# Feed-forward stages with a new order on every engine, and the token buffer's constants written by VectorE

### Which function is being tuned?

```python
# _L0_ffn_ref
gf = _global_net(x.mean(axis=1, keepdims=True), ...)      # 128 -> 64 -> 32 -> 1, once
out = x
for _ in range(NUM_CYCLES):                               # 3
    tf = _coupling_net(out, ...)                          # 128 -> 128 -> 64 -> 32 -> 1, gelu, then sigmoid
    combined = 0.7 * gf + 0.3 * tf
    coupling = BASE_COUPLING + adaptive_range * (combined - 0.5) * 2.0
    out = out + coupling * _twist(out)

# reference
x = x + 0.5 * _L0_ffn_ref(_layernorm(x), ...)
x = x + _L0_attn_ref(_layernorm(x), w_qkv, w_out)
x = x + 0.5 * _L0_ffn_ref(_layernorm(x), ...)
```

### Which lines change?

- The zeros and ones of `tok` are written by VectorE ahead of its wait for x, no longer by GpSimd behind the constants of `vst`.
- In the first cycle of each stage TensorE does both first layers, then the global net's layers and the products of `both` one at a time between the layers of the two halves; the last layer of half 1 stands behind all four products of `both`.
- In the second stage the transposes of both halves come ahead of both first layers, with 3 and 4 warm matmuls instead of 5 and 6; ScalarE takes its work in the order that answers to this.
- In the later cycles the transposes of half 0 follow the last layer of half 1 at once, and the warm matmuls are 6, 3, 2, 3, 7 instead of 3, 4 (cycle 2 only), 3, 2, 3, 4.
- VectorE moves both `keep_u` behind both `next_z` of the first cycle; in the first stage the layer norm's last steps for half 0 are mixed with the end of half 1, and the small addition that gives `var` is a function of its own (`variance`).

```diff
-START_WARM = 5, 6
-CYCLE_WARM = 3, 4, 3, 2, 3, 4
+START_WARM = 3, 4
+CYCLE_WARM = 6, 3, 2, 3, 7
 
@@ gpsimd, attention_constants
-                by_column = tok[:].rearrange("p e n t h c -> p (e n t h) c")
-                nc.gpsimd.memset(by_column[:, :, MAX_COL:HC], 0.0).then_inc(s("tok_ready"), 1)
-                pool.wait_ge(s("tok_ready"), 1)
-                nc.gpsimd.memset(by_column[:, PAIRS * T * 2:, MAX_COL:MAX_COL + 2], 1.0).then_inc(s("tok_ready"), 1)
 
@@ vector
                 last.then_inc(s(f"ln_mv{a}"), 1)
+
+            def variance(call, a):
                 dve.wait_ge(s(f"ln_mv{a}"), call + 1)
                 nc.vector.tensor_scalar(var[:, tiles(a)], mv[:, tiles(a), 1], EPS, None, ALU.add)\
                     .then_inc(s(f"ln_var{a}"), 1)
@@ vector, feed_forward
                 dve.wait_ge(s("s0_done"), n + 1)
                 coupling(n, 0, 0)
                 next_z(n, 0, 0)
-                keep_u(n, 0)
                 take_z(n, 1)
                 coupling(n, 0, 1)
                 next_z(n, 0, 1)
-                next_u(n, 0)
-                keep_u(n, 1)
-                next_u(n, 1)
+                for a in range(2):
+                    keep_u(n, a)
+                    next_u(n, a)
...
-                for a in range(2):
-                    coupling(n, 2, a)
-                    finish(n, a)
-                    if n == 0:
-                        dve.wait_ge(s(f"y_done{a}"), HALF_T)
-                        moments(1, a, xs[1])
+                coupling(n, 2, 0)
+                finish(n, 0)
+                if n == 0:
+                    dve.wait_ge(s("y_done0"), HALF_T)
+                    token_stats(1, 0, xs[1])
+                coupling(n, 2, 1)
+                if n == 0:
+                    aggregate(1, 0)
+                finish(n, 1)
+                if n == 0:
+                    variance(1, 0)
+                    dve.wait_ge(s("y_done1"), HALF_T)
+                    moments(1, 1, xs[1])
 
             nc.vector.memset(h3[64:65].rearrange("p a c -> p (a c)"), 1.0).then_inc(s("weights_ready"), 1)
+            by_column = tok[:].rearrange("p e n t h c -> p (e n t h) c")
+            nc.vector.memset(by_column[:, :, MAX_COL:HC], 0.0).then_inc(s("tok_ready"), 1)
+            dve.wait_ge(s("tok_ready"), 1)
+            nc.vector.memset(by_column[:, PAIRS * T * 2:, MAX_COL:MAX_COL + 2], 1.0).then_inc(s("tok_ready"), 1)
             for a in range(2):
                 dve.wait_ge(s(f"x_in{a}"), 16)
                 moments(0, a, xs[0])
@@ scalar, feed_forward
-                take_xT(2 * n, 0)
+                for a in range(2):
+                    take_xT(2 * n, a)
                 if n == 0:
-                    take_xT(2 * n, 1)
                     act.wait_ge(s("weights_ready"), 2)
                     act.wait_ge(s("small_in"), 16)
-                    gelu1(first, 0)
-                else:
-                    gelu1(first, 0)
-                    take_xT(2 * n, 1)
-                gelu1(first, 1)
+                for a in range(2):
+                    gelu1(first, a)
+                global1(n)
                 gelu2(first, 0)
-                global1(n)
+                if n:
+                    global2(n)
                 gelu2(first, 1)
+                if n == 0:
+                    global2(n)
                 gelu3(first, 0)
-                global2(n)
+                global3(n)
                 tanh(first, 0)
-                global3(n)
                 gelu3(first, 1)
                 tanh(first, 1)
@@ tensor, feed_forward
                 transpose_x(2 * n, 0)
                 if n:
                     keep_warm(START_WARM[0], P)
-                    layer1(n, 0)
-                    transpose_x(2 * n, 1)
+                transpose_x(2 * n, 1)
+                if n:
                     keep_warm(START_WARM[1], P)
-                else:
-                    transpose_x(2 * n, 1)
-                    layer1(n, 0)
-                layer1(n, 1)
+                for a in range(2):
+                    layer1(n, a)
                 if n == 0:
                     pe.wait_ge(s("rest_in"), 16)
+                global1(n)
                 layer2(first, 0)
-                global1(n)
+                both(n, 0, 0)
                 layer2(first, 1)
+                global2(n)
                 layer3(first, 0)
-                global2(n)
-                both(n, 0, 0)
+                both(n, 0, 1)
+                global3(n)
+                layer3(first, 1)
                 layer4(first, 0)
-                global3(n)
-                both(n, 0, 1)
-                layer3(first, 1)
                 both(n, 1, 0)
+                both(n, 1, 1)
                 layer4(first, 1)
                 fill = CYCLE_WARM
                 for c in range(1, CYCLES):
                     it = first + c
-
-                    keep_warm(fill[0], P)
                     for k in range(HALF_T):
                         turn_z(n, c, 0, k)
-                    if c > 1:
-                        keep_warm(fill[1], P)
-                    else:
-                        both(n, 1, 1)
+                    keep_warm(fill[0], P)
                     layer2(it, 0)
                     for k in range(HALF_T):
                         turn_z(n, c, 1, k)
-                    keep_warm(fill[2], P)
+                    keep_warm(fill[1], P)
                     layer3(it, 0)
                     layer2(it, 1)
+                    keep_warm(fill[2], P)
+                    layer4(it, 0)
                     keep_warm(fill[3], P)
-                    layer4(it, 0)
+                    layer3(it, 1)
                     keep_warm(fill[4], P)
-                    layer3(it, 1)
-                    keep_warm(fill[5], P)
                     layer4(it, 1)
```

More of the change, by code:

```diff
@@ L391, in moments @@
                 aggregate(call, a)
+                variance(call, a)
             def normalise(call, a, src):
@@ L566, in _ @@
             aggregate(2, 0)
+            variance(2, 0)
             residual(1)
@@ L570, in _ @@
             aggregate(2, 1)
+            variance(2, 1)
             for a in range(2):
```

### What does the profiler show before the change?

The page is one execution under the profiler, slowest core; times in us unless marked ns, Lnnn a source line. Parts: engine busy times, 40 slices in busy tenths (PEclk is TensorE's granted clock), DMA queues, the critical chain, the costliest instruction groups (busy, mean ns, idle before and its releaser), DMA issues.

```text
span 113.8 us, 2038 instructions; the slowest of 8 cores (113.2 to 113.8 us)
## 1 busy us (share of the span) xinstructions
PE 100.1 (88%) x739; PEld 47.9 (42%) x739; DVE 75.4 (66%) x182; ACT 71.5 (63%) x158; POOL 47.5 (42%) x94
## 2 busy tenths in 40 slices
PE   6978988986979598999899999999999987998880
PEld 2235646634923333432223322213445645755650
DVE  0581686395649979998998989692413484178652
ACT  4127355662184389999999998999977304635550
POOL 8971298942059999930101010100000045068970
PEclk9999999999999999999999999999999999999998
DMA  2942000000000000000000000000000000000002
GB/s 72 158 116 87 0 0 6 0 3 0 0 3 3 0 0 6 0 0 0 0 6 0 0 0 0 6 0 0 0 0 0 6 0 0 0 0 0 9 0 92
DMA packets 1018, 1.63 MB, mean 14 GB/s; under 512 B 112, under 2 KB 752, under 8 KB 1008
## 3 DMA queue, kind: packets, MB, share of 16 engines
q1 hardware_dynamic: 720, 0.99, 3.3%
q10 hardware_dynamic: 288, 0.51, 1.9%
HBM read 1.23 MB, written 0.26 MB: 13 GB/s over the span
## 4 chain that ended last, share of the span: by engine, by line
PE 48%; DVE 17%; ACT 14%; POOL 9%; DMA 5%; issue 4%; SPq 0%; DVEq 0%; POOLq 0%; ACTq 0%
PE ps L932 11%; DVE nmax L526 6%; ACT probs L698 6%; PE ps L916 6%; DMA smalls<-small 5%; PE ps L744 4%; PE ps L721 4%; PE ps L894 3%; PE ps L757 3%; PE ps L867 3%; PE ps L751 3%; PE ps L737 2%; PE ps L762 2%; PE ps L731 2%; DVE stats L377 2%
## 5 line engine op out<-in xcount | busy, mean ns | idle before, releaser
L526 DVE TENSOR_REDUCE nmax<-ps 128x2 f32<-128x1024 f32 x32 | 37.5, 1218 | 4.0 <-PE ps L894 4.0
L698 ACT ACTIVATE probs<-ps 128x512 f32<-128x512 f32 x64 | 33.6, 612 | 3.0 <-PE ps L916 2.8
L721 PE MATMUL ps<-warm 128*128 128x128 bf16 (+1 forms) x139 | 26.6, 310 | 1.1 <-POOL warm L278 1.1
L916 PE MATMUL ps<-qmst,qkst 64*128 64x512 bf16 x64 | 17.5, 381 | 0.7 <-ACT qmst L581 0.2
L932 PE MATMUL ps<-probs,vst 128*32 128x512 f32 (+1 forms) x160 | 16.9, 516 | 0.2
L721 PEld LDWEIGHTS ps<-warm 128*128 128x128 bf16 x139 | 12.1, 108 | 9.8 <-issue 4.2
L894 PE MATMUL ps<-qkst 64*128 64x512 bf16 x64 | 13.3, 382 | 0.8 <-DVE qkst L517 0.6
L283 POOL TENSOR_TENSOR rstd<-var,minus_half 128x2 f32<-128x2 f32 x6 | 4.2, 707 | 22.5 <-DVE var L386 22.4
L916 PEld LDWEIGHTS ps<-qmst,qkst 64*128 64x128 bf16 x64 | 5.0, 93 | 13.9 <-ACT probs L698 10.4
L867 PE MATMUL ps<-ident_bf,tok 128*128 128x128 bf16 x96 | 8.1, 220 | 2.4 <-POOL tok L255 1.5
L364 POOL CAST tok<-nmax 128x8 bf16<-128x8 f32 x4 | 0.9, 218 | 20.6 <-DVE nmax L526 20.6
(11 more groups left out here) (102 smaller groups left out, 154.4 us busy)
## 6 DMA issues: line engine op xcount, KB each, us to landing
larges<-large SPq DMA_DIRECT2D x1, 384.0 KB, 3.0
smalls<-small ACTq DMA_DIRECT2D x1, 369.0 KB, 6.0
out<-x SPq DMA_DIRECT2D x2, 128.0 KB, 1.7
smalls<-small SPq DMA_DIRECT2D x1, 196.0 KB, 5.7
x<-x ACTq DMA_DIRECT2D x1, 128.0 KB, 3.4
x<-x SPq DMA_DIRECT2D x1, 128.0 KB, 3.2
```

What stands on the lines that cost most here:

```text
L526: nc.vector.tensor_reduce(nmax[:, p, lt], ps[:, bank:bank + 2, :], AX_X, ALU.max, negate=True).then_inc(s("s_used"), 1)
L698: nc.scalar.activation(probs[:, of % SLOTS, S * at:S * at + S], ps[:, bank, :], ACT.Exp, scale=SCALE)\
L721: nc.tensor.matmul(ps[:, bank, 0:columns], warm[:, 0:P], warm[:, 0:columns], start=True, stop=True)
L916: last = nc.tensor.matmul(ps[:, bank, :], qkst[rows, p, 1, P * at:P * at + P], qmst[rows, p, :], start=True, stop=True)
```

### What were the times without the change?

| what | value |
|---|---|
| median of three runs | 115.65 us (115.52 to 115.69) |
| the profiled execution | 115.62 us, span 113.8 us |
| granted TensorE clock, eight cores | 0.989 to 1.000 |
| PE busy | 100.1 us (88%) |
| DVE busy | 75.4 us (66%) |
| ACT busy | 71.5 us (63%) |
| POOL busy | 47.5 us (42%) |
| first feed-forward stage, in the timeline | 6.9 to 25 us |
| second feed-forward stage, in the timeline | 93 to 112 us |

### What was expected?

The prediction took GpSimd's chain to bound the gain in both feed-forward stages: 0.5 us in the second plus 0.2 us in the first make 0.7 us, so 115.65 - 0.7 = 114.95 us, range 114.3 to 115.7 us.

### Did it help?

Run time went down by 1.2%.

The changed kernel takes 114.22 us (median of 4 runs), against 115.67 us for the kernel before in the same comparison: 1.45 us less, a ratio of 0.9876 with a 95% interval of 0.9841 to 0.9912. It is faster, as forecast, but by twice the forecast 0.7 us, and the time lies just under the stated range.

The account below looks back on a forecast made before the run.

Parts of the forecast that it names:

- The start gives nothing: Kernel start: VectorE's zeros take some 2.2 us, ending before x; first transposes wait for weights until 6.93 us; no gain.
- Half 1's first-layer products reach VectorE earlier and TensorE turns (transposes) its z 0.3 to 0.4 us earlier: Second stage, first cycle: half 1 gets its products earlier; its turn moves from 102.80 us to 102.4 to 102.5 us.
- Half 0's third layer behind that turn: Second stage, TensorE's queue: half 0's third layer, behind half 1's turn, gains about 0.3 us.
- Half 0 turns its z 0.2 to 0.5 us later: First cycle: half 1's last layer waits for both its products, each about 0.7 us, delaying half 0's turn 0.2 to 0.5 us.
- The last tanh comes 0.7 us earlier: End of second stage: the last tanh could move from 110.63 us to about 109.9 us.
- The later cycles' adjoining transposes: Last cycle of the second stage: adjoining transposes add some 0.3 us of gain.
- GpSimd caps the second stage at 0.5 us: Second stage: GpSimd limits the gain to 0.25 us of idle plus about 0.25 us from an earlier start, 0.5 us.
- The end of the first stage hangs on GpSimd: First stage: first coupling hardly moves; gain is at most GpSimd's 0.26 us of idle, say 0.2 us.
- The way to a slower kernel: Both stages: products ahead of last layer and half 0's turn cost 0.3 us each, unrecovered: 116.25 us; chance of slower 0.13.

### Why the prediction had the right side and half the size

The kernel takes 115.67 us before the change and 114.22 us after it. The main cause of the 1.45 us is the new order of the first cycle in both feed-forward stages: with that cycle alone put back (and with it the place of the transposes at the start of the second stage) the kernel took 115.22 us, 1.0 us more than with the change, 0.82 us of it in the second stage and 0.17 us in the first. Which piece of the new order gives how much wasn't separated by runs. The second part is the end of the first stage on VectorE, 0.36 us in the traces. The remaining 0.15 us of the second stage are what the new later cycles gave beside the old first cycle (18.13 against 18.28 us). The prediction summed 0.5 us for the second stage and 0.2 us for the first; they gave 0.97 and 0.53 us.

**The start gives nothing: right.** The zeros and ones moved to VectorE, which is done with them at 2.6 us while x comes at 3.75 us, and TensorE waits for the weights until 7.00 us. With them back on GpSimd the first coupling came at 13.18 us, as with the change. The size of the memset was off: 2.2 us was said for 2048 columns of zeros, worked out from a memset of 256 float32 columns in 0.27 us, and they took 0.91 us, issued as 1024 columns of uint32. The Trainium skill, VectorE: DVE Perf Modes, section "Zero memsets can be issued as uint32 (trn2)", says that a memset of zeros over bf16 can be issued with half the elements; this trace agrees on the form (1024 for 2048 columns).

**Half 1's first-layer products reach VectorE earlier and TensorE turns (transposes) its z 0.3 to 0.4 us earlier: right in kind, half the size.** Counted from the first normalisation of the second stage, TensorE turned half 1 at 10.00 us before and at 9.25 us after, 0.75 us earlier. Part of it is that the first coupling itself came 0.26 us earlier, which the prediction counted for GpSimd but not for this turn. Before, that coupling stood on VectorE behind its work on a product of `both` (99.76 us) and behind the global net's `s0` (99.97 us), although its tanh had long been over (98.98 against 100.22 us); after, both are done first and the coupling waits only for the tanh. The other part, 0.49 us, is that both products of half 1 now stand ahead of its last layer: before, its coupling waited on VectorE for the second one, which TensorE started at 101.31 us. Half 0's third layer behind that turn, for which 0.3 us was forecast, came 0.90 us earlier.

**Half 0 turns its z 0.2 to 0.5 us later: wrong.** Counted in the same way it came at 8.15 us before and at 7.82 us after. The last layer of half 1 stands ahead of it on TensorE in both kernels, and it came no later with both products ahead of it (7.75 us before, 7.67 us after, counted in the same way): before, it waited for half 1's third layer and its gelu, which now come earlier, and the two products took 1.11 us together instead of 0.7 us each. After, it started at 100.00 us, when half 0's z was being written, so it held the turn up hardly at all.

**The last tanh comes 0.7 us earlier: mis-sized.** From the stage's first normalisation it started 17.83 us before and 16.79 us after, 1.04 us earlier. The later cycles' adjoining transposes, for which 0.3 us was said, aren't what was missing: with only the later cycles put back the kernel took 114.39 us, at most some 0.15 us more. The missing part is the first cycle's, as in the step on half 1.

**GpSimd caps the second stage at 0.5 us: the step that failed.** The prediction took the way that GpSimd could move as the bound of the whole stage. But in the kernel before, GpSimd wasn't what ended it: the last coupling started at 110.82 us, right behind the last tanh, which was over at 110.79 us, and it did so too when a memset of 0.60 us in the kernel before made GpSimd's chain end 0.14 us later (115.34 us beside 115.39 us). TensorE and ScalarE were about 0.3 us behind GpSimd's chain. So the stage gained first that lag, and with it all of GpSimd's own advance: 0.26 us from the first coupling, 0.29 us of idle time that went away, and 0.1 us because a pair of GpSimd's multiplications took 0.96 instead of 1.06 us, which is luck, as the prediction had nothing of it: on the one core where it took 1.08 us the stage was 0.13 us longer. Together the last of these multiplications began 0.66 us earlier in the stage. Half 1's final update began 1.79 us behind that before and 1.48 us after: the 0.31 us are the lag, and 0.66 + 0.31 = 0.97 us. Only after the change does GpSimd bound the stage: the chain of waits is GpSimd's alone from 99.79 to 108.09 us.

**The end of the first stage hangs on GpSimd: the other step that failed.** What GpSimd's idle time was to give came about as forecast, 0.17 us against 0.2 us on the slowest core (0.29 us on six others, where that pair of multiplications took 0.96 or 0.97 us in this stage too, instead of the slowest core's 1.08 us), but the order on VectorE was put at nothing. GpSimd had its last operand ready at 23.24 us before, and the final update of half 1 began at 24.55 us. VectorE was what came last, with half 0's update and statistics ahead of half 1's last coupling. Moved ahead of half 0's aggregate and `var`, that coupling started at 23.72 instead of 24.30 us, and the stretch to the last normalisation fell from 4.38 to 4.02 us. With the old order put back it was 4.38 us again in two kernels, with 9 and with 12 warm matmuls behind the stage. The second of them took about 114.44 us, 0.2 us more than the changed kernel, though the intervals overlap; the traces carry the 0.36 us.

**The way to a slower kernel** was that the products ahead of half 1's last layer cost 0.3 us in each stage. Nothing in the trace shows such a loss. What the prediction didn't have among its risks is TensorE's clock. The change leaves TensorE idle for 1.14 to 1.28 us behind the first stage, against 1.13 to 1.14 us before. In the profiled execution all cores kept 2.4 GHz there, but one of the four executions took 114.99 us, with two cores at a mean clock of 0.984 and 0.985. That those two fell at this place wasn't seen, since that execution has no trace here; it is argued from traces of other kernels. With only the old end of the first stage put back TensorE idled for 1.51 to 1.65 us there, two of eight cores of the trace fell to 1.2 GHz behind it, each of the ten executions had a core at a mean clock of 0.985 or less, and the kernel took 115.45 us. Three more warm matmuls in that kernel brought the idle time to 0.85 to 0.99 us and the time to about 114.44 us. So the new end of the first stage is worth 0.36 us by itself, and beside the new first cycle it also saves the other 0.7 us or so, the cost of the falls. It doesn't rule them out: with TensorE idle for 1.15 to 1.28 us, as in the changed kernel, and only the token buffer's constants back on GpSimd, one core fell at this place, and seven of ten executions had a core at 0.985 or less. The kernel before isn't free of them either, as three of 19 executions (116.77 to 116.91 us) had one at 0.977 to 0.980. More warm matmuls in the changed kernel itself weren't tried.

### What carries over to other kernels?

When two chains run side by side to the end of a stage, write down when each of them is ready and which one the last instruction followed at once: the shorter one's room is no cap on the gain, it comes on top of the lag of the longer one. Then look for what stands between an operand that is ready and the instruction that takes it: 1.3 us of VectorE's other work stood there, and it was read wrongly as GpSimd's. And whoever shortens the work around a stage's border should also look at how long TensorE idles across it, since a fixed number of warm matmuls covers less of it when TensorE is done with its stage sooner: with the new end of the first stage TensorE idled for 0.91 to 0.92 us beside the old first cycle and for 1.14 to 1.28 us beside the new one.

### What did the runs show of the hardware?

- TensorE's granted clock fell from 1.00 to 0.50 on single cores behind short idle times: with the old end of the first stage put back, on 2 of 8 cores, which had been idle for 1.52 and 1.64 us, while others with the same idle time stayed at 1.00. It also fell behind 1.28 us on one core with the token buffer's constants back on GpSimd, behind 1.14 to 1.28 us on none of 8 cores of the changed kernel, and behind 0.85 to 0.99 us on none of 8 with three more warm matmuls. From the last normalisation to the first residual sum of attention the three cores that fell took 64.04, 64.12 and 63.67 us, against 63.12 us on the changed kernel's slowest core: the fall cost 0.92, 1.00 and 0.55 us. Three more warm matmuls took the kernel with the old end of the first stage from 115.45 us to about 114.44 us, scaled to the same kernel before.
- The Trainium skill, TensorE: Matmul & The Clock Gate, section "What's actually happening", names two states, 1.2 and 2.4 GHz, and says that what watches the activity runs freely, not tied to the kernel's start. These runs agree on the two levels, and cores with equal idle times that fared differently fit the second; no run here tests it.
- Small operations of VectorE and GpSimd that overlap differ in length with the moment at which they meet. On all eight cores of the kernel before, VectorE's `acc` (two tiles in SBUF in, one out) started 0.36 to 0.38 us behind the start of a pair of GpSimd's multiplications and took 0.41 to 0.42 us, and the pair 1.05 to 1.06 us. After the change `acc` starts 0.03 to 0.04 us behind the pair: on seven cores `acc` took 0.65 or 0.66 us and the pair 0.96 or 0.97 us, on the eighth 0.42 and 1.08 us. That moves GpSimd's chain by 0.1 us. What decides between the two wasn't tried.
